# Regrouping attention probabilities through DRAM in six transfers a unit, with the keys dealt in runs of 32

## The chip, the cores and the metric

One core of a Trainium2 chip runs the whole program. The metric is the device time of one execution in microseconds (us). TensorE is called PE in the rows, VectorE DVE, ScalarE ACT, GpSimd POOL, and SyncE SP. SP computes nothing: it waits on semaphores and issues DMAs.

## The reference

A decoder block over x of shape (4, 512, 512). Every matrix product is done in three passes on a high and a low part of each float32 factor.

```python
x = x + attention(layernorm(x))        # 16 heads, latents of 128 and 384
x = x + cross_attention(layernorm(x), ctx_1024)
x = x + experts(layernorm(x))          # 8 routed experts, top 2, and a shared one

# attention, for each head h and batch b (512 queries, 512 keys):
scores = einsum('bqhd,bkhd->bhqk', q, k) * scale
probs = softmax(scores, axis=-1)
attn = einsum('bhqk,bkhd->bqhd', probs, v).reshape(b, s, H * D)
output = attn @ W_O.T + W_O_b
```

Only the way the attention's `probs` are transposed between the softmax and the product with v is touched.

## The kernel before

**Stages.** First the latents are projected (`projections`, four batches in the order 2, 3, 0, 1): keys' latents stay in SBUF as `ckvT` (128 latent rows by 2048 tokens, high and low) and, transposed through `turn(b)` on PE, as `ckv`; the queries' latents are stored to DRAM (`cq_dram`) and loaded back unit by unit. Then comes the attention loop, then cross attention, then the experts.

**The attention loop.** A unit is one head of one batch; there are 64 (`UNITS`), heads in pairs within each batch, eight units to a lap (`LAP`). Each engine runs its own program of iterations `u`, kept in step by semaphores alone; several units are in flight. In iteration `u`:

- PE computes the scores of unit u+1 in four tiles of 128 queries (3 matmuls each, in banks 0 and 1 in turn), the query projection of unit u+2 (9 matmuls), the product with v of unit u-2 (12) and two tiles of the output projection (12).
- DVE takes the row maximum of each score tile (`negmax`), turns one 32-by-32-block tile of unit u-1 (`turn_block(s)`, from `regroup` into `block_t`), scales the result of unit u-3 (`mix_f`), and makes the low parts of q and the additions into `resid`.
- ACT makes `probs` = exp(score tile) and the high parts; POOL makes low parts.
- SP moves `probs` of unit u into `regroup`, so that a 128-by-128 transpose can be done as 32-by-32 block transposes: the query rows of quadrant g (32 partitions) and the key group a have to swap places. It also sends the 512 inverse row sums through DRAM (`inverse_sums`) and broadcasts them to all partitions (`inv_row`).

Iterations with u%8 of 4 to 7 also fold weights of the next head pair on PE (`fold`): M into `m_sb` (4 and 6), N into `n_sb` (5 and 7), and the next iteration's query projection waits for them.

Both `probs` and `regroup` have two slots. ACT may write `probs` of unit u+1 only when unit u-1 has left that slot (the wait on `regrouped`), and SP may write `regroup` only when DVE has turned unit u-2 (`blocks_turned`). A last item: `sorted_dram`, used by the experts much later, must be zero; SP stores one 256 KB tile of zeros in each of 56 iterations.

**Inner order of the keys.** Block tile j takes every fourth key of each group of 128 (`(k j)`, k outer), so the transpose reads `regroup` at a stride of four elements; `turn(b)` on PE reads `ckvT` at the same stride so that v's rows have the same order.

Of the kernel before, what the change touches and what calls it, by code (L numbers as in the profile page):

```python
# [28 lines left out]
P = 128  # L29
# [35 lines left out]
def decoder_kernel(nc, x, proj_w, proj_b, heads_w, uq_b, uv_b, o_b, ctx_t, qk_w, qk_b,  # L65
# [4 lines left out]
    routed_dram = sorted_dram  # L70
    inv_dram = nc.dram_tensor("inverse_sums", [2, P * QT], F32, kind="Internal").ap()
    cq_dram = nc.dram_tensor("cq_latents", [B, P, 2 * KQ * S], F32, kind="Internal").ap()

    with ExitStack() as life:
# [44 lines left out]
        xn1 = sb("xn1", [P, QT, D], F32, early)  # L119
        early.close()  # L120
# [95 lines left out]
        turned = sem("turned")  # L216
        turned_high = sem("turned_high")
# [7 lines left out]
        regrouping = sem("regrouping")  # L225
        inv_storing = sem("inv_storing")
# [300 lines left out]
        def _(sp):  # L527
# [14 lines left out]

            sp.wait_ge(ob_zero, 1)
# [4 lines left out]
            for b in range(B):  # L548
                sp.wait_ge(proj_split, proj_no["latent", b, KQ])
                sp.dma_start(cq_dram[ORDER[b]], f32(cqT[:, b % 2])).then_inc(cq_spilled[b % 2], 16)  # L550
                if b == 1:
                    sp.wait_ge(fold_split, 4)
                    load_head("M", 2)
                    load_head("N", 2)
            sp.wait_ge(zero_ready, 1)

            def iteration(u, lap):
                if has(u):
                    slot = u % 2
                    sp.wait_ge(exp_done, QT * (u + 1) + lap * (QT * LAP))  # L560
                    sp.sem_inc(regrouping, 1)
                    hold(sp, blocks_turned, QT * (u - 1) + lap * (QT * LAP))
                    for d in range(G):
                        for g in range(G):
                            a = (g + d) % G
                            sp.dma_start(regroup[32 * a:32 * a + 32, slot, g], probs[32 * g:32 * g + 32, slot, a]).then_inc(regrouped[slot], 16)  # L566
                    sp.wait_ge(rowinv_ready, u + 1 + lap * LAP)
                    sp.sem_inc(inv_storing, 1)
                    hold(sp, inv_loaded[slot], 16 * (u // 2) + lap * (16 * LAP // 2))
                    sp.dma_start(inv_dram[slot].rearrange("(p t) -> p t", t=QT), rowinv[:, QT * slot:QT * slot + QT]).then_inc(inv_stored[slot], 16)  # L570
                if has(u - 1):
# [5 lines left out]
                if 0 <= u < UNITS - LAP:  # L577
                    sp.dma_start(sorted_dram[bass.ds((u + lap * LAP) * P, P), :].rearrange("p (k c) -> p k c", k=KD),  # L578
                                 zero_rows[:].unsqueeze(1).to_broadcast([P, KD, P])).then_inc(zeroed, 16)
# [53 lines left out]
        def _(pool):  # L633
            norms = [0]

            def inverse_std(which=0):
# [10 lines left out]
                               pattern=[[-1, P]], channel_multiplier=1).then_inc(ident_ready, 1)  # L647
            for b in range(B):
                inverse_std()

# [100 lines left out]
        def _(act):  # L751
# [38 lines left out]
            def iteration(u, lap):  # L790
# [8 lines left out]
                for s in range(QT):  # L799
                    if has(u + 1):  # L800
                        n = QT * (u + 1) + s
                        if s == 0 and has(u - 1):
                            act.wait_ge(regrouped[(u - 1) % 2], 16 * G * G * ((u - 1) // 2 + 1) + lap * (16 * G * G * LAP // 2))
# [142 lines left out]
        def _(dve):  # L946
# [86 lines left out]
            def iteration(u, lap):  # L1033
# [3 lines left out]
                def turn_block(j):  # L1037
                    if j == 0:
                        dve.wait_ge(regrouped[w % 2], 16 * G * G * (w // 2 + 1) + lap * (16 * G * G * LAP // 2))
                    hold(dve, pt_low, QT * (w - 1) + j + 1 + tiles if w else 0)  # L1040
                    dve.transpose(block_t[:, j].rearrange("p (b r) -> p b r", r=32),  # L1041
                                  regroup[:, w % 2].rearrange("p g t (k j) -> p (g t) j k", j=QT)[:, :, j, :]).then_inc(blocks_turned, 1)
# [273 lines left out]
        def _(pe):  # L1316
# [30 lines left out]
            def turn(b):  # L1347
                pe.wait_ge(proj_split, proj_no["latent", b, 0])
# [5 lines left out]
                for part in range(2):  # L1354
                    for t in range(QT):
                        keys = ckvT[:, part, ORDER[b] * S:(ORDER[b] + 1) * S].rearrange("p (k j) -> p j k", j=QT)[:, t]
                        op = pe.transpose(bank[6 + part][:, t * P:(t + 1) * P], f32(keys), ident[:])
# [272 lines left out]
```

## Time and profile before

| | us |
|---|---|
| median of 3 runs | 1616.56 (1609.32, 1616.56, 1616.56) |
| profiled execution | 1608.49 |
| its span, first to last instruction | 1606.9 |
| busy: PE / DVE / ACT / POOL | 1397.2 / 992.7 / 670.6 / 611.2 |
| attention loop | about 107 to 950 |

Busy shares are averages over stages with different limits: PE at 87% of the span is not PE at its limit in the loop. The loop is read from what each engine waits for and from SP's own time, which does not count as busy. The profiled execution's time is 1.6 us more than its span and 8.1 us less than the median.

### The profile page before, as it was taken

How to read it: one execution, taken by the hardware profiler on the slowest of the kernel's cores; microseconds unless marked ns; L12 is line 12 of the kernel's file. 1: busy time of each engine (PE TensorE's matmuls, PEld its weight loads, DVE VectorE, ACT ScalarE, POOL GpSimd, SP SyncE). 2: the span in 40 equal slices, each digit the busy share in tenths (PEclk: the TensorE clock that was granted, in tenths of full speed). 3: DMA queues.
4: the chain of work that ended last, by engine and by line, in shares of the span. 5: the costliest groups of instructions: out<-in, count | busy, mean ns of one | idle time of the engine just before them, and what ended most of it. 6: DMA issues, size and time to landing. Idle time of an engine off the chain costs nothing.

```text
span 1606.9 us, 23677 instructions
## 1 busy us (share of the span) xinstructions
PE 1397.2 (87%) x6662; PEld 1147.4 (71%) x6663; DVE 992.7 (62%) x1631; ACT 670.6 (42%) x1426; POOL 611.2 (38%) x513
## 2 busy tenths in 40 slices
PE   4877888898988888989889957898999999999996
PEld 4755766676766666767666735677899888888995
DVE  5635867777868777778687846765633322332554
ACT  2324545454545454545454533443323443543221
POOL 0003444444544444545444674102270332241332
PEclk9998999999999999999999988998999999999998
DMA  4336676767676767676766440003252344343453
GB/s 160 133 112 196 170 202 169 205 177 198 185 202 174 210 162 211 173 204 182 195 175 188 115 112 14 1 1 121 87 214 83 126 139 168 135 143 115 146 161 104
DMA packets 135967, 239.76 MB, mean 149 GB/s; under 512 B 33041, under 2 KB 61713, under 8 KB 130162
## 3 DMA queue, kind: packets, MB, share of 16 engines
q1 hardware_dynamic: 116194, 138.93, 31.3%
q10 hardware_dynamic: 9648, 57.68, 11.0%
q0 software_dynamic: 10080, 42.61, 7.7%
q8 instruction: 22, 0.36, 0.1%
q14 instruction: 23, 0.19, 0.0%
HBM read 120.49 MB, written 43.12 MB: 102 GB/s over the span
## 4 chain that ended last, share of the span: by engine, by line
SPq 43%; PE 24%; DMA 10%; issue 8%; DVE 7%; ACT 4%; POOL 2%; ACTq 0%; DVEq 0%; POOLq 0%
SPq L566 36%; PE bank L294 7%; PE bank L296 6%; PE bank L295 6%; DMA picked<-sorted_rows,choice_row 4%; DMA rows<-sorted_rows 3%; DMA regroup<-probs 2%; SPq L578 2%; SPq L570 2%; SPq L576 1%; PE bank L1526 1%; DVE block_t L1041 1%; DVE xnT L984 1%; POOL picked L743 1%; DVE xn L969 1%
## 5 line engine op out<-in xcount | busy, mean ns | idle before, releaser
L657 POOL TENSOR_TENSOR pT<-block_t,pT 128x512 fp32r<-128x512 f32 x256 | 328.1, 1289 | 380.3 <-ACT pT L753 380.3
L1041 DVE STREAM_TRANSPOSE block_t<-regroup 128x512 f32<-128x512 f32 x256 | 280.9, 1097 | 122.1 <-DMA regroup<-probs 119.9
L806 ACT ACTIVATE probs<-bank,negmax 128x512 f32<-128x512 f32 x256 | 176.3, 689 | 424.8 <-DVE negmax L1053 246.6
L294 PE MATMUL bank<-ew,xT 128*128 128x352 f32 (+1 forms) x544 | 182.2, 335 | 2.0 <-DVE xT L984 1.8
L1053 DVE TENSOR_REDUCE negmax<-bank 128x1 f32<-128x512 f32 x256 | 173.5, 678 | 14.1 <-PE bank L296 13.8
L296 PE MATMUL bank<-ew,xT 128*128 128x352 f32 (+1 forms) x544 | 176.3, 324 | 0.0
L295 PE MATMUL bank<-ew,xT 128*128 128x352 f32 (+1 forms) x544 | 176.0, 324 | 0.0
L294 PE MATMUL bank<-ckvT,qT 128*128 128x512 f32 x256 | 110.8, 433 | 65.0 <-ACT probs L806 50.0
L753 ACT ACTIVATE pT<-block_t 128x512 fp32r<-128x512 f32 x256 | 158.4, 620 | 3.8 <-PE bank L296 2.9
L702 POOL TENSOR_TENSOR ew<-ew_raw,ew 128x1408 f32 (+5 forms) x29 | 65.4, 2278 | 191.5 <-ACT ew L753 191.4
L294 PE MATMUL bank<-pT,ckv 128*128 128x512 f32 x256 | 112.8, 441 | 18.4 <-POOL pT L657 18.4
L294 PE MATMUL bank<-cqT,m_sb 128*128 128x512 f32 x192 | 83.7, 436 | 50.6 <-DVE n_sb L984 30.2
L294 PEld LDWEIGHTS bank<-ckvT,qT 128*128 128x128 f32 x256 | 49.6, 194 | 99.8 <-ACT probs L806 64.1
L664 POOL TENSOR_TENSOR mixT<-mix_f,mixT 128x512 fp32r<-128x512 f32 x64 | 82.8, 1294 | 95.2 <-ACT mixT L753 95.2
L1270 DVE TENSOR_TENSOR hid<-silu_g,bank 128x352 f32<-128x352 f32 x68 | 35.4, 520 | 134.7 <-ACT silu_g L903 134.7
L294 PE MATMUL bank<-n_sb,mixT 128*128 (+1 forms) x256 | 102.4, 400 | 5.9 <-POOL mixT L664 4.2
L294 PEld LDWEIGHTS bank<-ew,xT 128*128 128x128 f32 x544 | 103.1, 190 | 4.4 <-DVE xT L984 2.5
L295 PE MATMUL bank<-ckvT,qT 128*128 128x512 f32 x256 | 103.7, 405 | 0.0
L296 PE MATMUL bank<-ckvT,qT 128*128 128x512 f32 x256 | 103.6, 405 | 0.0
L295 PEld LDWEIGHTS bank<-ew,xT 128*128 128x128 f32 x544 | 103.4, 190 | 0.0
L295 PE MATMUL bank<-pT,ckv 128*128 128x512 f32 x256 | 103.3, 404 | 0.0
L296 PEld LDWEIGHTS bank<-ew,xT 128*128 128x128 f32 x544 | 102.9, 189 | 0.0
(198 smaller groups left out, 3083.8 us busy)
## 6 DMA issues: line engine op xcount, KB each, us to landing
regroup<-probs SPq DMA_DIRECT2D x1024, 64.0 KB, 2.0
cqT<-cq_latents ACTq DMA_DIRECT2D x30, 1536.0 KB, 8.2
inv_row<-inverse_sums SPq DMA_DIRECT2D x64, 256.0 KB, 3.4
sorted_rows<-zero_rows SPq DMA_DIRECT2D x56, 256.0 KB, 3.7
ew_raw<-gate_up_w POOLq DMA_DIRECT2D x10, 1408.0 KB, 6.0
rows<-sorted_rows SPq DMA_DIRECT2D x36, 256.0 KB
sorted_rows<-y_out ACTq DMA_DIRECT2D x36, 256.0 KB, 2.0
rows<-xn SPq DMA_DIRECT2D x32, 256.0 KB
```

The costliest lines, as they stand in the source:

```text
L294: pe.matmul(acc, lhs[1], rhs[0], start=first, stop=False)
L295: pe.matmul(acc, lhs[0], rhs[1], start=False, stop=False)
L296: return pe.matmul(acc, lhs[0], rhs[0], start=False, stop=final)
L566: sp.dma_start(regroup[32 * a:32 * a + 32, slot, g], probs[32 * g:32 * g + 32, slot, a]).then_inc(regrouped[slot], 16)
L657: pool.tensor_tensor(pT[:, 1, j, :], block_t[:, j], f32(pT[:, 0, j, :]), ALU.subtract).then_inc(pt_low, 1)
L664: pool.tensor_tensor(mixT[:, x // 2 % 2, x % 2, 1, :], mix_f[:], f32(mixT[:, x // 2 % 2, x % 2, 0, :]), ALU.subtract).then_inc(mixT_low, 1)
L702: op = pool.tensor_tensor(ew[0:rws, pos % 2, 1, c0:c1], ew_raw[0:rws, c0:c1], f32(ew[0:rws, pos % 2, 0, c0:c1]), ALU.subtract)
L753: return act.activation(dst, src, ACT.Copy, scale=scale)
L806: act.activation(probs[:, (u + 1) % 2, :, s, :], bank[s % 2][:].rearrange("p (a k) -> p a k", a=G), ACT.Exp, bias=negmax[:, n % 8:n % 8 + ...
L1041: dve.transpose(block_t[:, j].rearrange("p (b r) -> p b r", r=32), regroup[:, w % 2].rearrange("p g t (k j) -> p (g t) j k", j=QT)[:, :, j ...
L1053: dve.tensor_reduce(negmax[:, n % 8:n % 8 + 1], bank[s % 2][:], AX.X, ALU.max, negate=True).then_inc(negmax_ready, 1)
L1270: dve.tensor_tensor(hid[:], silu_g[:], bank[1][:, 0:EH], ALU.mult).then_inc(hid_ready, 1)
```

## The change

- **Two stores in place of sixteen copies.** As soon as two of the four query tiles of unit u have been exponentiated, SP stores them (512 KB, runs of 1 KB) to a new DRAM tensor `probs_dram`; then the other two.
- **Four loads.** After the store of the inverse sums SP waits for both stores to have landed (`probs_stored`) and for the slot of `regroup`, and loads one key group `a` into each quadrant of partitions (256 KB each, runs of 2 KB).
- ACT's wait for a free `probs` slot is now on `probs_stored`.
- **Keys dealt in runs of 32.** Block tile j is now 32 neighbouring keys of each group (`(j k)`), so the DVE transpose reads runs of 32 elements. POOL copies `ckvT` of each batch into a new tile `keys` in that order (two copies a batch), and PE's `turn(b)` waits for and reads `keys`.
- **The zero stores** leave the loop: 14 follow each of the four stores of query latents in the projection stage.

```diff
+                for i in range(FILL * (LAPS - 1) // B * b, FILL * (LAPS - 1) // B * (b + 1)):
+                    sp.dma_start(sorted_dram[i * P:(i + 1) * P, :].rearrange("p (k c) -> p k c", k=KD),
+                                 zero_rows[:].unsqueeze(1).to_broadcast([P, KD, P])).then_inc(zeroed, 16)
...
-                    sp.wait_ge(exp_done, QT * (u + 1) + lap * (QT * LAP))
-                    sp.sem_inc(regrouping, 1)
-                    hold(sp, blocks_turned, QT * (u - 1) + lap * (QT * LAP))
-                    for d in range(G):
-                        for g in range(G):
-                            a = (g + d) % G
-                            sp.dma_start(regroup[32 * a:32 * a + 32, slot, g], probs[32 * g:32 * g + 32, slot, a]).then_inc(regrouped[slot], 16)
+                    for half in range(2):
+                        part = slice(half * QT // 2, (half + 1) * QT // 2)
+                        sp.wait_ge(exp_done, QT * u + 2 * half + 2 + lap * (QT * LAP))
+                        sp.sem_inc(regrouping, 1)
+                        if half == 0:
+                            hold(sp, regrouped[slot], 16 * G * (u // 2) + lap * (16 * G * LAP // 2))
+                        sp.dma_start(probs_dram[slot].rearrange("a p (t k) -> p a t k", t=QT)[:, :, part, :],
+                                     probs[:, slot, :, part, :]).then_inc(probs_stored[slot], 16)
                     sp.wait_ge(rowinv_ready, u + 1 + lap * LAP)
...
+                    hold(sp, blocks_turned, QT * (u - 1) + lap * (QT * LAP))
+                    sp.sem_inc(regrouping, 1)
+                    sp.wait_ge(probs_stored[slot], 32 * (u // 2 + 1) + lap * (32 * LAP // 2))
+                    for a in (0, 2, 1, 3):
+                        sp.dma_start(regroup[32 * a:32 * a + 32, slot].rearrange("p g t k -> p g (t k)"),
+                                     probs_dram[slot, a].rearrange("(g r) x -> r g x", g=G)).then_inc(regrouped[slot], 16)
...
-                    sp.dma_start(sorted_dram[bass.ds((u + lap * LAP) * P, P), :].rearrange("p (k c) -> p k c", k=KD),
-                                 zero_rows[:].unsqueeze(1).to_broadcast([P, KD, P])).then_inc(zeroed, 16)
...
+                pool.wait_ge(proj_split, proj_no["latent", b, 0])
+                hold(pool, turned, 2 * b)
+                for part in range(2):
+                    pool.tensor_copy(keys[:, part].rearrange("p (j a k) -> p a j k", j=QT, a=G),
+                                     f32(ckvT[:, part, ORDER[b] * S:(ORDER[b] + 1) * S]).rearrange("p (a j k) -> p a j k", j=QT, a=G)
+                                     ).then_inc(keys_dealt, 1)
...
-                                  regroup[:, w % 2].rearrange("p g t (k j) -> p (g t) j k", j=QT)[:, :, j, :]).then_inc(blocks_turned, 1)
+                                  regroup[:, w % 2].rearrange("p g t (j k) -> p (g t) j k", j=QT)[:, :, j, :]).then_inc(blocks_turned, 1)
...
-                        keys = ckvT[:, part, ORDER[b] * S:(ORDER[b] + 1) * S].rearrange("p (k j) -> p j k", j=QT)[:, t]
-                        op = pe.transpose(bank[6 + part][:, t * P:(t + 1) * P], f32(keys), ident[:])
+                        op = pe.transpose(bank[6 + part][:, t * P:(t + 1) * P], keys[:, part, t * P:(t + 1) * P], ident[:])
```

SP's program at the end of the projections and for the first two units of the loop, before (names are destination and source, then the shape of one transfer):

```order
L550 DMA cq_latents<-cqT 128x3072 x2
L533 DMA pack<-heads_w 128x512
L533 DMA pack<-heads_w 128x640
L550 DMA cq_latents<-cqT 128x3072 x2
L566 DMA regroup<-probs 32x512 x16
L570 DMA inverse_sums<-rowinv 128x4
L578 DMA sorted_rows<-zero_rows 512x1x128
L566 DMA regroup<-probs 32x512 x16
L570 DMA inverse_sums<-rowinv 128x4
L576 DMA inv_row<-inverse_sums 128x512
L578 DMA sorted_rows<-zero_rows 512x1x128
```

The same place of the changed program:

```order
L555 DMA cq_latents<-cqT 128x3072
L557 DMA sorted_rows<-zero_rows 512x1x128 x14
L537 DMA pack<-heads_w 128x512
L537 DMA pack<-heads_w 128x640
L555 DMA cq_latents<-cqT 128x3072
L557 DMA sorted_rows<-zero_rows 512x1x128 x14
L555 DMA cq_latents<-cqT 128x3072
L557 DMA sorted_rows<-zero_rows 512x1x128 x14
L572 DMA regrouped_probs<-probs 128x4x256 x2
L577 DMA inverse_sums<-rowinv 128x4
L582 DMA regroup<-regrouped_probs 32x4x512 x4
L589 DMA inv_row<-inverse_sums 128x512
```

A full unit had 19 DMAs (16 + 3) on SP's queue and has 8; the third and fourth stores of query latents now stand behind 14 zero stores each.

POOL's program in the projection stage of the changed kernel, where before there were only the four `rstd` rows:

```order
L651 TENSOR_TENSOR rstd<-vareps,neg_half 128x4 x2
L666 COPY keys<-ckvT 128x4x4x32 x2
L651 TENSOR_TENSOR rstd<-vareps,neg_half 128x4
L666 COPY keys<-ckvT 128x4x4x32 x2
L651 TENSOR_TENSOR rstd<-vareps,neg_half 128x4
```

Two copies a batch are added, behind the next batch's `rstd`.

## Rows read from the trace of the kernel before

**Rows 1.** The page: the chain that ended last, by line, share of the span.
```profile
SPq L566 36%; PE bank L294 7%; PE bank L296 6%; PE bank L295 6%; DMA picked<-sorted_rows,choice_row 4%; DMA rows<-sorted_rows 3%; DMA regroup<-probs 2%; SPq L578 2%; SPq L570 2%; SPq L576 1%; PE bank L1526 1%; DVE block_t L1041 1%; DVE xnT L984 1%; POOL picked L743 1%; DVE xn L969 1%
```

**Rows 2.** Timeline of SP's queue for one unit: start, us, line, operation.
```profile
241.41 10.05 SPq L566 DMA_DIRECT2D regroup<-probs  x16
251.65 0.44 SPq L570 DMA_DIRECT2D inverse_sums<-rowinv  x1
252.22 0.37 SPq L576 DMA_DIRECT2D inv_row<-inverse_sums  x1
252.81 0.63 SPq L578 DMA_DIRECT2D sorted_rows<-zero_rows  x1
253.64 10.78 SPq L566 DMA_DIRECT2D regroup<-probs  x16
```

**Rows 3.** DVE's groups, whole span: busy us, mean ns, idle before by releaser.
```profile
L1041 DVE STREAM_TRANSPOSE block_t<-regroup 128x512 f32<-128x512 f32 x256 | 280.9, 1097 | 122.1 <-DMA regroup<-probs 119.9 <-POOL pT L657 1.8
L1072 DVE TENSOR_TENSOR resid<-resid,bank 128x512 f32<-128x512 f32 x128 | 84.6, 661 | 19.9 <-PE bank L296 18.5
L1061 DVE TENSOR_TENSOR mix_f<-bank,inv_row 128x512 f32<-128x512 f32 x64 | 66.3, 1036 | 0.0
```

**Rows 4.** Window of one lap: us, engines' busy us, PEclk, DMA share, GB/s.
```profile
234.00:342.36 108.36, 94.29 (x382) 72.92 (x381) 81.47 (x114) 52.05 (x116) 51.04 (x41) 0.95 0.67 187
```

**Rows 5.** Two of its eight iterations: PE, PEld, DVE, ACT, POOL busy.
```profile
292.43:306.28 13.85, 13.19 (x53) 10.48 (x53) 10.48 (x16) 6.67 (x15) 6.00 (x5) 0.88 0.63 154
...
332.07:342.36 10.29, 10.29 (x46) 8.32 (x45) 9.37 (x15) 6.29 (x14) 6.41 (x6) 1.00 0.87 253
```

**Rows 6.** DVE's waits within that lap: us in total, times, longest.
```profile
DVE block_t L1041 <- DMA regroup<-probs: 16.1, 5, 5.9
```

**Rows 7.** Timeline around the end of an N fold.
```profile
501.45 0.69 DVE L1072 TENSOR_TENSOR resid<-resid,bank 128x512 f32<-128x512 f32 x1
502.37 1.23 DVE L994 SCALAR_TENSOR_TENSOR ob_sum<-pack,uvb,ob_sum 128x512 f32<-128x512 f32 x1 [0.23 <-ACT n_sb L753]
503.52 0.68 DVE L984 SCALAR_TENSOR_TENSOR n_sb<-bank,n_sb 128x512 f32 x1
504.25 0.79 PE L294 MATMUL bank<-cqT,m_sb 128*128 128x512 f32 x1 [2.14 <-DVE n_sb L984]
```

**Rows 8.** PE's waits behind the two M folds of the lap.
```profile
278.81 0.51 PE L294 MATMUL bank<-cqT,m_sb 128*128 128x512 f32 x1 [1.56 <-DVE m_sb L984]
306.42 0.51 PE L294 MATMUL bank<-cqT,m_sb 128*128 128x512 f32 x1 [0.66 <-DVE m_sb L984]
```

**Rows 9.** The page: DMAs: KB each, median us from issue to landing.
```profile
regroup<-probs SPq DMA_DIRECT2D x1024, 64.0 KB, 2.0
cqT<-cq_latents ACTq DMA_DIRECT2D x30, 1536.0 KB, 8.2
inv_row<-inverse_sums SPq DMA_DIRECT2D x64, 256.0 KB, 3.4
```

**Rows 10.** Windows: copies alone; weight loads alone; zeros and copies; first loads.
```profile
112.00:116.00 4.00, 3.05 (x12) 2.17 (x12) 1.90 (x4) 0.78 (x2) 0.00 (x0) 1.00 0.45 109
33.00:38.00 5.00, 5.00 (x25) 4.06 (x24) 3.05 (x5) 1.52 (x3) 0.00 (x0) 1.00 0.34 118
119.50:120.50 1.00, 0.65 (x2) 0.56 (x3) 1.00 (x2) 0.29 (x2) 0.00 (x0) 0.50 0.93 259
10.00:18.00 8.00, 1.94 (x8) 1.57 (x8) 4.47 (x13) 1.19 (x2) 1.05 (x1) 1.00 1.05 387
```

**Rows 11.** The page: ACT's DMA queue: packets, MB, share of 16 engines.
```profile
q10 hardware_dynamic: 9648, 57.68, 11.0%
```

**Rows 12.** Entry of the loop, and POOL's costliest group of the page.
```profile
90.75 0.33 SPq L550 DMA_DIRECT2D cq_latents<-cqT  x1
95.87 0.69 ACT L819 ACTIVATE qT<-bank,qb_now 128x512 fp32r<-128x512 f32 x1 [5.44 <-DMA cq_latents<-cqT]
...
L657 POOL TENSOR_TENSOR pT<-block_t,pT 128x512 fp32r<-128x512 f32 x256 | 328.1, 1289 | 380.3 <-ACT pT L753 380.3
```

## What the change will do, forecast before its run

> **What bounds the kernel now.** I read the chain that ended last first, since PE's 87% says nothing of a single stage. 36% of the span stands under L566, SP's issue of the 64 KB copies [rows 1]: the chain runs through a queue, not an engine. SP's timeline shows why. For one unit the 16 copies take 10.05 us to issue, and three more DMAs follow; the next unit's copies begin 12.23 us after (253.64 - 241.41) [rows 2]. Over a lap a unit takes 108.36 / 8 = 13.5 us [rows 4]. DVE pays for it: it stands idle 119.9 us before its transposes, for the DMAs that fill `regroup` [rows 3], 16.1 us of it in this lap [rows 6].
>
> What comes next when that wait goes? In the iteration 332.07 to 342.36, which had neither a fold nor a wait for `regroup`, PE is busy for all of its 10.29 us and DVE for 9.37 [rows 5]. So 10.29 us is PE's floor. A lap without the waits is 108.36 - 16.1 = 92.3 us, of which 8 x 10.29 = 82.3 are that floor and 10.0 the four folds: their matmuls, and PE's waits behind them, 2.14 us after an N fold [rows 7] and 1.56 and 0.66 after M folds [rows 8].
>
> **The change part by part.** The sum is made against the profiled 1608.5 us. The median of the runs shown is 1616.6, 8 us above; two of the three runs stand there.
>
> *SP's queue.* 16 x 0.63 us (10.05 / 16) and a zero store go, six DMAs come. At 0.63 us each they are 3.8, with 0.8 for `inverse_sums` and `inv_row` 4.6 us a unit [rows 2]. SP stops being a bound. What decides instead is a chain: last exp of unit u, second store landed, four loads issued and landed, first transpose. It may last one iteration, 10.29 us, and about 1 us more (an estimate: a row maximum stands ahead of the transpose on DVE), 11.3 us. Its cost: a 1536 KB store landed in 5.1 us (95.87 - 90.75) [rows 12], so 512 KB, a third, should take 3.2 us by taking off the bytes at the first loads' 387 GB/s [rows 10] (1.05 MB less is 2.7; I take 3.2 for sharing the engines). The loads: three further issues, 1.9 us, and the last one's landing, 3.4 us like `inv_row`'s 256 KB [rows 9]: 5.3. Together with 0.1 to start 8.6 us, 2.7 us inside what is allowed. All 119.9 us of waits go [rows 3].
>
> ACT's wait is for the stores alone now, which is earlier still: nothing. What SP does while it waits for `probs_stored` holds up `inv_row` of unit u-1 and the next unit's first store, neither wanted for several us.
>
> *The transpose.* No row has it at runs of 32. The nearest speak clearly: two DVE operations of the same shape, `resid` with everything contiguous, 661 ns, and `mix_f`, which reads `inv_row` at a stride of four floats, 1036 ns [rows 3]. The transpose reads at that stride too and takes 1097. I take 0.65 us, between 0.55 and no change at 1.10. The Trainium skill (SBUF — State Buffer, Door 1: The DMA port swizzle) gives the same cause: accesses within one 16-byte line run at full rate, each step to a new line pays. The trace agrees by those 661 and 1036 ns.
>
> 4 x 0.45 = 1.8 us a unit leaves DVE, but PE's floor hides nearly all of it. Behind an N fold PE waits for resid, ob_sum and n_sb, 0.69 + 1.23 + 0.68 us after the last output matmul [rows 7], with no transpose among them: this wait stays. The M waits of 1.56 and 0.66 [rows 8] should both come to about 0.6, and a few tenths go elsewhere: 1.5 us a lap, 7 laps with folds, -10 us. If the transpose keeps its 1.10 us this term is gone and no more.
>
> *Zeros before the loop.* A zero store was hidden in the loop and cost SP 0.63 us a unit, counted above. Now 14 stand behind each store of query latents, 8.9 us of issues. Their bytes, 14 x 0.262 MB = 3.67 MB, take 13 us at about 280 GB/s (259 GB/s at a share of 0.93 [rows 10]). The last store of query latents, issued at 90.75, has the previous 14 ahead of it in the queue, and ACT's first loop instruction waits for exactly that store [rows 12]. The queue's backlog, three stores of 4 us and 28 zero stores after 57.6, reaches about 95 to 96 instead of 91: +4 us. The last 14 then stand ahead of the first `probs` stores: +1. I book +5, between 0 (if they keep pace with their issue) and +12.
>
> *Keys.* Two copies a batch on POOL, at most its two-input 1.29 us each [rows 12]. They lie beside the batch's three remaining latents, 36 matmuls or some 8 us. Nothing; without that cover 4 x 2.6 = 10 us.
>
> *DMA engines.* I count in us of all 16 engines (share x time). Before, a unit has 0.67 x 108.36 / 8 = 9.1 [rows 4]. The 16 copies are 0.45 x 10.05 = 4.5 of it; weight loads give 0.34 x 5 us for 0.59 MB, 2.9 us a MB; zeros with copies 0.93 us for 0.259 MB, 3.6 a MB, so a zero store is 0.9 [rows 10]. ACT's large transfers cost 0.110 x 1606.9 us for 57.68 MB, 3.1 a MB, over the whole span [rows 11]. The loads of 2 KB runs are like the weights': 1.05 MB x 2.9 = 3.0. The stores of 1 KB runs lie between: x 3.4 = 3.6. After: 9.1 - 4.5 - 0.9 + 3.0 + 3.6 = 10.3 us in a unit of about 11.3, a share of 0.91 against 0.67. That is tight: the fullest iteration before had 0.87 [rows 5], but the first loads held 1.05 for 8 us [rows 10]. ACT's 1536 KB loads come every second unit and took 8.2 us beside the copies [rows 9]; there the chain will sometimes pass 11.3. DVE's new slack takes up one or two us of it. I book +5.
>
> *PE's clock.* After waits it fell: 0.88 in an iteration that began just after PE had idled behind an N fold, 1.00 in the plain one [rows 5]. There DVE hid it; PE now bounds. 0.12 x 13.85 = 1.7 us a lap at most, +5 for the loop.
>
> **Sum.** -119.9 - 10 + 5 + 5 + 5 = -115, so 1608.5 - 115 = 1494 us. A mean unit of the loop goes from some 13 to about 11.3 us.
>
> **The rivals.**
>
> *A. The chain is late in every second unit.* ACT's load and the first store share the engines with the loads. For it: 8.2 us landings [rows 9] and the share of 0.91. Against it: 2.7 us of reserve. With both transfers slow, 5.1 us for the store and 8.2 for the loads, a chain is 13.3 and its unit 12.3; if that happens in two of three units, the mean unit is 12.0: 60 x 0.7 = +42 less the 5 booked, 1531 us. The Trainium skill (DMA: Bandwidth & Descriptors, Anatomy of one DMA — SWDGE (gpsimd) path) speaks for such a chain: about 2 us fixed per transfer, mostly until DRAM confirms its last byte, then bytes at 436 GB/s. By its figures, given for the other issue path, the chain has an estimated 3.2 us for the store and 4.4 for 1 MB of loads, under my 8.6, so it leaves the sum alone.
>
> *B. The large transfers are as costly per byte as the small copies* (4.5 us a MB at their share of 0.45, [rows 10]). Then a unit has 9.1 - 4.5 - 0.9 + 9.4 = 13.1 us of DMA work, and at a share of 0.87 it lasts 15.1: slower, by 60 x 2 = 120 us, some 1730. It turns slower when the DMA work of a unit passes 0.87 x 13 = 11.3 us. Against it: each copy gave an engine only two packets of 2 KB, so the per-packet cost stood bare, while the weight loads at the same packet size took 2.9 us a MB.
>
> *C. The waits go, but PE's floor is lower than I think*: the wait after N folds shrinks too, the zeros cost nothing, the clock holds. 1608.5 - 119.9 - 20 = 1469.
>
> *D. The chain becomes the period, near 13 us:* no gain, 1600 to 1617.
>
> **How the numbers follow.** My forecast, 1475 to 1515: 0.52. A and milder DMA limits, 1515 to 1575: 0.27. C: 0.07. D: 0.06, half of it a gain over 0.5%. B and other slower ends: 0.08. A difference within 0.5% (8 us) is no change for this measurement. Faster 0.52 + 0.27 + 0.07 + 0.03 = 0.89, same 0.03, slower 0.08. The range 1470 to 1575 leaves out B, D and most of C, under 2 in 10.
>
> **What would show it.** Right: DVE's wait for `regroup` from 119.9 to under 15 us; transposes of 0.55 to 0.7 us; plain iterations of 10.3 us with PE busy throughout; a DMA share near 0.9 in the loop; SP waiting for `probs_stored` and `exp_done`; ACT's first `qT` at about 100. Wrong: transposes near 1.1 us; loads that land over 7 us after issue, or stores over 5; iterations that alternate between 10.3 and 13 or more.

## The result: 1.1% faster, where 7% was forecast

The changed kernel takes 1595.6 us (median of four runs, 1591.8 to 1596.4), the kernel before 1613.4 (four runs, 1609.3 to 1616.6). The ratio is 0.9886, 95% interval 0.9853 to 0.9919: faster, clear of the noise, but 102 us behind the forecast of 1494 and outside its range.

The page of the kernel after: the span, the busy times, the chain that ended last by engine and by line.
```profile
span 1594.1 us, 23181 instructions
PE 1403.4 (88%) x6662; PEld 1160.5 (73%) x6663; DVE 898.7 (56%) x1631; ACT 670.8 (42%) x1426; POOL 617.4 (39%) x521
PE 44%; DMA 21%; DVE 11%; ACT 9%; issue 9%; SPq 2%; POOL 2%; ACTq 1%; DVEq 1%; POOLq 0%
PE bank L298 14%; PE bank L300 13%; PE bank L299 13%; DMA regroup<-regrouped_probs 7%; DMA regrouped_probs<-probs 7%; DMA picked<-sorted_rows,choice_row 3%; DVE negmax L1071 3%; DMA rows<-sorted_rows 3%; ACT pT L771 2%; SPq L582 1%; PE bank L1543 1%; ACT qT L837 1%; ACT probs L824 1%; DVE xnT L1002 1%; PE bank L1560 1%
```
SP's queue no longer stands in the chain: 36% before under L566 alone [rows 1], 2% now for the whole queue. In its place stand two waits for DMAs, 7% for the stores and 7% for the loads, 14% of 1594 us.

The same page: DVE's transposes (busy us, mean ns, idle before by releaser), ACT's queue, and the DMAs (KB each, median us from issue to landing).
```profile
L1059 DVE STREAM_TRANSPOSE block_t<-regroup 128x512 f32<-128x512 f32 x256 | 179.2, 700 | 101.9 <-DMA regroup<-regrouped_probs 98.0
...
q10 hardware_dynamic: 9648, 57.68, 9.7%
...
regrouped_probs<-probs SPq DMA_DIRECT2D x128, 512.0 KB, 6.8
regroup<-regrouped_probs SPq DMA_DIRECT2D x256, 256.0 KB, 4.2
cqT<-cq_latents ACTq DMA_DIRECT2D x30, 1536.0 KB, 9.2
inv_row<-inverse_sums SPq DMA_DIRECT2D x64, 256.0 KB, 5.5
```
The transposes fell from 1097 to 700 ns as forecast. DVE's wait before them hardly moved: 119.9 us [rows 3] became 98.0, where under 15 was forecast (25.0 of the 98.0 fall before unit 8, where the loop fills). A store lands in 6.8 us at the median, not 3.2. Beside the new traffic `inv_row`'s load takes 5.5 us, after 3.4 [rows 9].

For a measure that leaves the ends of the program out, I take the loop from unit 8 to unit 56, each marked by its reciprocal of the row sums. Windows of both kernels, before and then after: us, busy us of PE, PEld, DVE, ACT and POOL, granted clock, DMA share, GB/s.
```profile
210.34:849.32 638.98, 556.46 (x2280) 428.35 (x2280) 487.76 (x674) 312.39 (x696) 306.14 (x240) 0.97 0.68 189
```
```profile
218.10:845.01 626.91, 557.69 (x2280) 435.71 (x2280) 417.12 (x673) 312.19 (x696) 306.97 (x240) 0.96 0.83 253
```
48 units took 638.98 us and take 626.91: 13.31 us a unit, then 13.06. The forecast had 11.3. PE issues the same 2280 matmuls. The DMA share rose from 0.68 to 0.83. DVE's wait for `regroup` in this window is 87.4 us before and 68.0 after.

PE's waits within that stretch of the kernel after: us in total, times, longest.
```profile
PE bank L298 <- ACT probs L824: 31.1, 10, 5.1
PE bank L298 <- DVE n_sb L1002: 25.7, 12, 2.1
PE bank L298 <- DVE m_sb L1002: 10.2, 12, 1.9
```
The second and third are the folds. I read the first as the regrouping: DVE stands before its transpose (in 19 of the 48 units), so the row maximum behind it and the exp come late, and PE waits for the exp in 10 of 48 units.

**One late unit.** SP's timeline of the kernel after: start, us, line, operation.
```profile
444.18 4.19 SPq L572 DMA_DIRECT2D regrouped_probs<-probs  x2
450.08 0.34 SPq L577 DMA_DIRECT2D inverse_sums<-rowinv  x1
456.86 1.75 SPq L582 DMA_DIRECT2D regroup<-regrouped_probs  x4
458.79 0.34 SPq L589 DMA_DIRECT2D inv_row<-inverse_sums  x1
459.32 0.94 SPq L572 DMA_DIRECT2D regrouped_probs<-probs  x2
...
466.58 1.75 SPq L582 DMA_DIRECT2D regroup<-regrouped_probs  x4
468.51 0.34 SPq L589 DMA_DIRECT2D inv_row<-inverse_sums  x1
469.11 2.83 SPq L572 DMA_DIRECT2D regrouped_probs<-probs  x2
```
The same stretch in the chain that ended last: start, us, what.
```profile
448.00 8.84 DMA regrouped_probs<-probs
...
459.88 6.68 DMA regrouped_probs<-probs
...
467.89 10.34 DMA regroup<-regrouped_probs
```
ACT and DVE at the two ends of these chains, from their timelines.
```profile
444.09 0.37 ACTq L842 DMA_DIRECT2D cqT<-cq_latents  x1
...
447.12 0.69 ACT L824 ACTIVATE probs<-bank,negmax 128x512 f32<-128x512 f32 x1 [1.41 <-DVE negmax L1071]
...
467.65 0.33 ACTq L842 DMA_DIRECT2D cqT<-cq_latents  x1
```
```profile
463.32 0.71 DVE L1059 STREAM_TRANSPOSE block_t<-regroup 128x512 f32<-128x512 f32 x1 [3.92 <-DMA regroup<-regrouped_probs]
...
478.26 0.71 DVE L1059 STREAM_TRANSPOSE block_t<-regroup 128x512 f32<-128x512 f32 x1 [5.75 <-DMA regroup<-regrouped_probs]
```
The last exp ends at 447.8, the first transpose starts at 463.3: a chain of 15.5 us, against 8.6 forecast and 11.3 allowed. Its store was issued 4 us behind ACT's 1536 KB load (444.09) and took 8.84. The loads then took some 6.5 (456.86 to 463.32). In the next unit the store took 6.68; its loads went out at 466.58, then ACT's next 1536 KB load at 467.65 and the following unit's first store at 469.11. The last load landed 10.34 us after its issue.

Windows of those 20 us, columns as above.
```profile
448.00:449.00 1.00, 1.00 (x6) 0.80 (x5) 1.00 (x4) 0.45 (x2) 0.50 (x1) 1.00 1.01 330
456.00:457.00 1.00, 1.00 (x6) 0.82 (x5) 0.80 (x2) 0.16 (x1) 0.97 (x1) 1.00 0.03 5
459.00:463.00 4.00, 4.00 (x19) 3.26 (x18) 0.40 (x1) 1.30 (x3) 2.55 (x2) 1.00 1.01 221
466.00:467.00 1.00, 0.55 (x2) 0.49 (x3) 1.00 (x3) 1.00 (x4) 0.01 (x1) 1.00 0.03 1
```
The engines are full for some microseconds (1.01) and then empty (0.03) while SP waits for the last store's semaphore. Both happen in one chain, and a mean share of 0.83 shows neither. These rows suggest that it takes the collision and the dependence together; the experiments have to tell.

### The profile page after: what moved, and what is told of

It is laid out like the page before. It is cut to its first block, busy times and chain, and to the rows that moved or that the text cites. A ratio compares the mean times of both kernels' runs of the same rounds, so it can differ in the third digit from the quotient of the medians.

```text
span 1594.1 us, 23181 instructions
## 1 busy us (share of the span) xinstructions
PE 1403.4 (88%) x6662; PEld 1160.5 (73%) x6663; DVE 898.7 (56%) x1631; ACT 670.8 (42%) x1426; POOL 617.4 (39%) x521
## 4 chain that ended last, share of the span: by engine, by line
PE 44%; DMA 21%; DVE 11%; ACT 9%; issue 9%; SPq 2%; POOL 2%; ACTq 1%; DVEq 1%; POOLq 0%
PE bank L298 14%; PE bank L300 13%; PE bank L299 13%; DMA regroup<-regrouped_probs 7%; DMA regrouped_probs<-probs 7%; DMA picked<-sorted_rows,choice_row 3%; DVE negmax L1071 3%; DMA rows<-sorted_rows 3%; ACT pT L771 2%; SPq L582 1%; PE bank L1543 1%; ACT qT L837 1%; ACT probs L824 1%; DVE xnT L1002 1%; PE bank L1560 1%
## 5 line engine op out<-in xcount | busy, mean ns | idle before, releaser
L1059 DVE STREAM_TRANSPOSE block_t<-regroup 128x512 f32<-128x512 f32 x256 | 179.2, 700 | 101.9 <-DMA regroup<-regrouped_probs 98.0
L682 POOL TENSOR_TENSOR mixT<-mix_f,mixT 128x512 fp32r<-128x512 f32 x64 | 82.8, 1293 | 183.1 <-ACT mixT L771 183.1
L720 POOL TENSOR_TENSOR ew<-ew_raw,ew 128x1408 f32 (+5 forms) x29 | 65.4, 2280 | 191.9 <-ACT ew L771 191.9
L298 PE MATMUL bank<-pT,ckv 128*128 128x512 f32 x256 | 114.1, 446 | 12.6 <-POOL pT L675 12.6
L1090 DVE TENSOR_TENSOR resid<-resid,bank 128x512 f32<-128x512 f32 x128 | 86.0, 673 | 62.9 <-PE bank L300 62.9
L298 PE MATMUL bank<-cqT,m_sb 128*128 128x512 f32 x192 | 82.3, 429 | 43.0 <-DVE n_sb L1002 30.2
L298 PEld LDWEIGHTS bank<-ew,xT 128*128 128x128 f32 x544 | 103.1, 189 | 4.4 <-DVE xT L1002 2.5
L299 PE MATMUL bank<-pT,ckv 128*128 128x512 f32 x256 | 104.9, 410 | 0.0
L300 PE MATMUL bank<-pT,ckv 128*128 128x512 f32 x256 | 103.6, 405 | 0.0
```

The lines of the kernel that those rows point to most:

```text
L298: pe.matmul(acc, lhs[1], rhs[0], start=first, stop=False)
L299: pe.matmul(acc, lhs[0], rhs[1], start=False, stop=False)
L300: return pe.matmul(acc, lhs[0], rhs[0], start=False, stop=final)
L682: pool.tensor_tensor(mixT[:, x // 2 % 2, x % 2, 1, :], mix_f[:], f32(mixT[:, x // 2 % 2, x % 2, 0, :]), ALU.subtract).then_inc(mixT_low, 1)
L720: op = pool.tensor_tensor(ew[0:rws, pos % 2, 1, c0:c1], ew_raw[0:rws, c0:c1], f32(ew[0:rws, pos % 2, 0, c0:c1]), ALU.subtract)
L1090: dve.tensor_tensor(resid[:, t, :], resid[:, t, :], bank[6 + m % 2][:], ALU.add).then_inc(out_added, 1)
```

## Experiments

Diffs are against the kernel after unless "before" is said; lines that only follow from the edit (slot counts in waits) are left out. "A unit" is the mean over units 8 to 56, from the same kind of window as above, read from one profiled execution. The four totals of one version lie up to 15 us apart, which over the loop is about 0.25 us a unit, so smaller differences between two units say little by themselves. Where no ratio is given, the total isn't compared: with other values in the attention, the routed part behind the loop gets other work.

**Undo one half, or do one half.** Does the transpose's time count at all? The kernel after with the old order of keys:
```
-  regroup[:, w % 2].rearrange("p g t (j k) -> p (g t) j k", j=QT)[:, :, j, :]
+  regroup[:, w % 2].rearrange("p g t (k j) -> p (g t) j k", j=QT)[:, :, j, :]
```


> The changed kernel with the old order of keys: the transpose and turn(b) read at a stride of four floats again and POOL's copies into keys are gone. Chain theory (the period of a unit is set by store, wait and load of the probabilities, and by PE in fold iterations): transposes go back from 0.70 to 1.10 us, and the time moves by less than 8 us from the changed kernel's 1595. Rival, the 102 us of transposing taken from DVE are what made the change faster at all: 1608 or more.

Ratio to before 0.9871 (0.9843 to 0.9899), 1591.7 us; a unit 12.95 us. The transposes are back at 1095 ns and cost nothing, as expected. They take DVE 101.1 us more; 30.0 of these had been its wait for the loads (68.0 us instead of 98.0), and the rest had been other idle time.

And the other half alone: before, with the new key order and its two POOL copies a batch, and the 16 copies kept.
```
-  regroup[:, w % 2].rearrange("p g t (k j) -> p (g t) j k", j=QT)[:, :, j, :]
+  regroup[:, w % 2].rearrange("p g t (j k) -> p (g t) j k", j=QT)[:, :, j, :]
```


> The kernel before (16 direct copies a unit, zeros in the loop) with only the new order of keys: transposes read runs of 32. If SP's issue of 19 DMAs a unit bounds it, as the forecast said, the time stays within 5 us of the kernel before, DVE's wait for regroup growing by what the transposes give up (from 120 to 150 us or more). Rival: DVE bounded too, then some 10 to 25 us faster.

1.0039 (1.0020 to 1.0058), 1615.8 us: no gain but a loss of 0.4%, whose cause no run shows. The transposes take 701 ns, and DVE's wait for the copies grew from 119.9 to 162.5 us, 42.6 of the 101.6 us saved on transposes, with the rest idle elsewhere.

So the new order of keys is not where the 1.1% came from. Two parts are left, the regrouping through DRAM and the zero stores' move out of the loop, and no run separates them. The move took 56 issues of 0.63 us [rows 2] off the queue that bound the loop, 35 us by that estimate and more than the 18 us measured. Whether the hop through DRAM gained anything by itself is therefore not shown.

**The dependence and the collision, each taken away alone.** First the dependence: the same stores and the same loads, but the loads read a DRAM tensor that was filled with zeros before the loop, so they wait for no store. All bytes stay.
```
-  sp.wait_ge(probs_stored[slot], 32 * (u // 2 + 1) + lap * (32 * LAP // 2))
   for a in (0, 2, 1, 3):
       sp.dma_start(regroup[32 * a:32 * a + 32, slot].rearrange(...),
-                   probs_dram[slot, a].rearrange("(g r) x -> r g x", g=G))
+                   still_dram[slot, a].rearrange("(g r) x -> r g x", g=G))
```


> The changed kernel with the four loads reading a DRAM tensor of zeros stored once ahead of the loop, so that they need not wait for this unit's stores; bytes in the loop are the same (the result is that of zero probabilities, so only the loop is compared; the entry costs some 10 us more). If the order store, then load makes the period: waits for regroup under 20 us and a unit of 11.6 us or less, DMA share up to 0.9. If the DMA engines' throughput makes it: the unit stays above 12.5 us, with a share of 0.83 or more.

Its window over the 48 units, and its two waits of PE in it.
```profile
215.69:790.01 574.32, 540.73 (x2280) 427.12 (x2280) 420.24 (x674) 312.62 (x696) 308.01 (x240) 0.98 0.87 276
...
PE bank L300 <- DVE n_sb L1007: 25.7, 12, 2.1
PE bank L300 <- DVE m_sb L1007: 7.9, 12, 0.7
```
A unit takes 574.32 / 48 = 11.96 us, more than the 11.6 expected, but DVE doesn't wait for `regroup` once in this window (the whole run has 21.9 us of it, nearly all where the loop begins). The DMA share is 0.87 and 276 GB/s, both above the kernel after's: the engines can carry this traffic in 11.96 us a unit. Stores still land in 5.9 us, loads in 5.0 and the 1536 KB loads in 8.1; that is harmless once nothing waits for the sum. Of PE's waits only the folds' are left. Of the 52.6 us between this stretch and the kernel after's, 17.0 are PE's own (557.7 - 540.7 for the same matmuls, at a clock of 0.96 against 0.98) and 35.6 are waits.

The loss has its place in a lap of eight units. Averaged over the six laps, the eight intervals between reciprocals are 12.7, 10.5, 10.5, 10.5, 11.6, 13.8, 12.5 and 13.8 us here, and 12.4, 10.5, 13.1, 11.4, 16.5, 14.0, 12.8 and 13.8 in the kernel after. Nearly all of it (2.6, 0.9 and 4.9 us) lies in three of eight units; the others differ by less than 0.3 us.

Then the collision: the chain stays, ACT's load of query latents shrinks from 1536 to 256 KB (the rest of `cqT` keeps old values).
```
-  act.dma_start(f32(cqT[:, visit % 2]), cq_dram[visit % B])
+  act.dma_start(f32(cqT[:, visit % 2])[:, 1, KQ - 1], cq_dram[visit % B][:, (2 * KQ - 1) * S:])
```


> The changed kernel with ACT's loads of query latents cut from 1536 to 256 KB (the other five sixths keep old values, which changes the routing later, so only the attention loop is compared: mean interval of DVE's reciprocals over 48 units, 13.31 us before and 13.06 changed). If collision with ACT's loads makes the stores and loads late: store landing falls from 6.8 to under 5 us, waits for regroup from 98 to under 30 us, the unit to 11.6 us or less. If the serial chain of store and load is late by itself: the unit stays above 12.5.

Its window over the 48 units.
```profile
203.72:778.03 574.31, 540.74 (x2280) 427.16 (x2280) 420.28 (x673) 312.60 (x696) 307.94 (x240) 0.98 0.75 221
```
11.96 us a unit again, to the hundredth, with the dependence in place; the stores land in 5.6 us (under 5 was expected), and DVE's wait falls to 20.3 us in the whole run. The expected 11.6 was too low in both experiments, for the reason given next; the direction is the one expected. PE's busy time is the same with these probabilities and with the zeros above, so the zeros aren't what made it shorter. So neither the dependence alone nor the traffic alone costs anything: the chain is late only together with the 1536 KB loads. Together they cost 13.06 - 11.96 = 1.10 us a unit, some 66 us over 60 units.

And 11.96 is a floor from something else. Is it DVE? The kernel without the dependence, with the old key order on top:


> The version whose loads read zeros stored ahead of the loop (no wait for this unit's stores), with the old order of keys, transposes of 1.10 us. It isolates what the shorter transpose is worth where regroup is never late; only the loop is compared. If TensorE is the floor with either transpose: 11.96 us a unit, give or take 0.1. If VectorE bounds the fold iterations, as the forecast's 1.5 us a lap had it: 12.15 us or more.

```profile
216.33:788.92 572.59, 539.14 (x2280) 426.65 (x2280) 492.31 (x674) 312.40 (x696) 306.79 (x240) 0.98 0.86 277
```
11.93 us with DVE 72 us busier (492.31 against 420.24, the transposes at 1096 ns). As expected in the first case, the floor isn't set by how busy DVE is, and the transpose isn't part of it. It is PE's: 540.73 us busy and 33.6 us of waits behind the folds.

**Can the collision be moved?** Replace ACT's load by two of 768 KB, one per unit:
```
+  act.dma_start(f32(cqT[:, visit % 2, 0]), cq_dram[visit % B][:, :KQ * S]...)   # odd q
+  act.dma_start(f32(cqT[:, visit % 2, 1]), cq_dram[visit % B][:, KQ * S:]...)   # even q
```


> The changed kernel with each 1536 KB load of query latents cut in two of 768 KB, issued in neighbouring iterations, all bytes kept. If it is the burst of these loads that makes one chain in two late, waits for regroup fall from 98 to 30 to 60 us and the time to 1545 to 1575. If it is the bytes and not the burst: no more than 5 us from 1595.

1.0033 (1.0009 to 1.0056), 1617.2 us; a unit 13.43. Stores now land in 8.3 us at the median, DVE waits 164.3 us. It is 1.5% slower than the kernel after, which neither case had expected: a load now goes out in each unit instead of every second one.

Or let SP issue it behind the four loads of `regroup` (ACT's own load is taken out):
```
+  if has(u + 2) and u % 2 and (u + 2) // 2 + 2 < VISITS:
+      sp.wait_ge(att_product, split_no("Q", u + 2, lap))
+      sp.dma_start(f32(cqT[:, visit % 2]), cq_dram[visit % B]).then_inc(...)
```


> The changed kernel with the 1536 KB loads of query latents issued by SP, in its own queue behind the four loads of an odd unit, instead of by ACT in the middle of an iteration; all bytes kept. If the collision with the loads makes them late and the order of a queue is kept, loads land sooner and the next unit's stores later: the time between 1570 and 1600. If no place in the queue helps, because store, wait and load plus 4 us of latents do not fit into a unit: 1600 or more.

0.9862 (0.9826 to 0.9899), 1592.6 us, a unit 12.90, DVE's wait 94.0 us: inside the expected 1570 to 1600, but not to be told from the kernel after. Behind the loads it meets the next unit's stores, which land in 7.1 us.

**The loads' shape and the wait between.** Each load of `regroup` writes 32 partitions. Here each writes all 128, with the same bytes (and the rows in the wrong places):
```
-  for a in (0, 2, 1, 3):
-      sp.dma_start(regroup[32 * a:32 * a + 32, slot]..., probs_dram[slot, a].rearrange("(g r) x -> r g x", g=G))
+  for g in (0, 2, 1, 3):
+      sp.dma_start(regroup[:, slot, g]..., probs_dram[slot, g])
```


> The changed kernel with the four loads going to all 128 partitions each (same bytes, same runs of 2 KB, but rows land in wrong places, so only the loop is compared). If loads to 32 partitions are slow because of how few partitions they reach, the four land in 4.5 us or less where they took 6.4 (456.9 to 463.3), waits for regroup fall under 50 us and the unit under 12.5 us. If not, the unit stays at 13.06 give or take 0.15.

```profile
213.57:828.58 615.01, 554.82 (x2280) 430.83 (x2280) 417.12 (x674) 312.11 (x696) 306.80 (x240) 0.97 0.77 256
```
The same bytes take a share of 0.77 instead of 0.83, a load lands in 3.6 us instead of 4.2, and a unit takes 12.81: 0.25 us of the 1.10. DVE still waits 87.6 us. The result lies between the two cases expected. It rests on one execution, whose total of 1581.0 us, with as many PE instructions, is 10.8 us below the fastest of the kernel after. The Trainium skill (SBUF — State Buffer, Door 1: The DMA port swizzle) says that bandwidth depends on how many of the 16 SBUF ports a transfer's partitions reach, and by its map 32 in a row reach 8. The trace agrees in direction: in the unit shown, with narrow loads and the next stores in flight, the engines were at 1.01 while 221 GB/s moved (459.00 to 463.00), and also at 1.01 while stores and ACT's load moved 330 (448.00).

The other shape: load the first half of the query tiles as soon as the first store has landed, 8 loads of 128 KB instead of 4 of 256.
```
+  for half in range(2):
+      sp.wait_ge(probs_stored[slot][half], ...)
       for a in (0, 2, 1, 3):
+          sp.dma_start(regroup[32 * a:32 * a + 32, slot, :, part]..., probs_dram[slot, a]...[:, :, cols])
```


> The changed kernel with each half of the query tiles loaded as soon as its own store has landed (8 loads of 128 KB a unit in runs of 1 KB, bytes as before). If what is late is the serial chain from the second store, it now has half of the loads behind it: waits for regroup fall from 98 us to under 60 and the time to 1560 to 1585. If the first half's loads only take rate from the second half's store: within 8 us of 1595.

0.9748 (0.9711 to 0.9784), 1574.3 us; a unit 12.80. The serial chain is shorter and the time 1.4% below the kernel after, as expected; DVE still waits 82.8 us, where under 60 was expected.

**Without the hop through DRAM.** In the kernel before, 36% of the chain was SP's issues [rows 1]. Keep the 16 direct copies, put the zeros ahead of the loop as the change does, and give four copies a unit to ACT:
```
-  for d in range(G):
+  for d in range(3):
...
+  for i in range(2 * s, min(4, 2 * s + 2)):       # ACT, s = 0 and 1
+      d, g = 3 + i // G, i % G
+      a = (g + d) % G
+      act.dma_start(regroup[32 * a:32 * a + 32, slot, g], probs[32 * g:32 * g + 32, slot, a])
```


> The kernel before with its 16 direct copies shared out (12 on SP, 4 on ACT) and the zero stores moved ahead of the loop: SP has 14 DMAs a unit, some 9 us, and a chain of one transfer instead of two. If the issue of SP was what the kernel before waited for, and 11.96 us is what a unit takes once regroup is never late (as two experiments with less work in the chain showed), the unit falls from 13.31 to 12.0 to 12.2 us and the time to 1535 to 1550. Rival, the direct copies are late for another reason (their own rate): the unit stays above 12.8.

0.9743 (0.9695 to 0.9791), 1576.0 us; a unit 12.86, DVE waits 42.0 us. That is a gain of 2.6%, but the unit was expected at 12.0 to 12.2 and is above the 12.8 of the rival, although the copies still land in 2.0 and 2.1 us. What holds it there wasn't isolated; ACT's issues are the suspect of the next two versions.

Eight on ACT (`range(2)` on SP, three, three and two on ACT):


> The same with 8 copies on SP and 8 on ACT (three in each of the first steps of an iteration). If ACT has room the time is as with 4 copies or up to 10 us better, since copies end sooner; if ACT's issues delay its exponentials, each costing some 0.6 us ahead of work that VectorE and TensorE wait for, it is 10 to 40 us slower than with 4.

0.9832 (0.9796 to 0.9869), 1585.8 us. That is 9.8 us slower than with four, at the edge of the second case expected. No wait for `regroup` is left at all, and yet a unit is 12.86: its plain iterations last 11.1 to 11.4 us instead of 10.5. ACT's idle time behind nothing but its own program grew with the issues. Before `mixT` it was 12.1 us in the window of 48 units with four issues on ACT, and with eight:
```profile
ACT mixT L753 <- issue: 37.5, 26, 1.7
```
That points at ACT as the bound; no run shows it alone.

Four on POOL instead, the engine that is idle longest, again from the kernel before with the zeros ahead of the loop and 12 copies left on SP:
```
+  if s == 0 and has(u):                            # POOL
+      for g in range(G):
+          a = (g + 3) % G
+          pool.dma_start(regroup[32 * a:32 * a + 32, slot, g], probs[32 * g:32 * g + 32, slot, a])
```


> As the version with 12 direct copies on SP and 4 on ACT, but the 4 on POOL, at the start of each iteration, behind one low part. POOL is busy 6.4 us of an iteration; 4 issues of 0.6 to 1 us fit. If the unit of 12.86 us there was ACT's issues in front of its exponentials, the unit is 12.2 to 12.5 here and the time 1545 to 1565. If POOL's low parts come late for TensorE's product with v, or its copies land late: 1575 or more.

0.9746 (0.9709 to 0.9782), 1570.4 us; a unit 12.57. The time lies between the two cases expected, and the ratio is that of the ACT version (0.9743): with the old order of keys no difference shows between the two engines. The units, 12.86 and 12.57, come from the slowest execution of the one and the fastest of the other. The new key order on top of the ACT version and of the POOL version:


> The version with 12 direct copies on SP and 4 on ACT, and the new order of keys (transposes in 0.70 us). If VectorE's time counts once regroup is seldom late: 8 to 20 us faster than 1576. If it does not, as in the two kernels where the transpose alone was changed: within 5 us of 1576, or a few us slower.

0.9705 (0.9665 to 0.9745), 1568.0 us, a unit 12.70: 8 us less than its parent, but the two intervals overlap, so it is not settled.


> Direct copies, 12 on SP and 4 on POOL, zeros ahead of the loop, and the new order of keys: the two best parts together. The transpose gave 0.5% with ACT's copies; if it does so here, 1560 to 1566 and a ratio of 0.966 to 0.971. If POOL's copies and the shorter transposes do not add up, 1570 or more.

0.9622 (0.9590 to 0.9654), 1551.3 us, the fastest and better than either case expected: 2.7% under the kernel after. The interval lies clear of its parent's, so here the contiguous transpose is worth 1.3%. It also lies clear of that of the ACT version with the same order of keys, so with this order POOL is the better place for the four copies. Its page and window:
```profile
L1064 DVE STREAM_TRANSPOSE block_t<-regroup 128x512 f32<-128x512 f32 x256 | 179.2, 700 | 48.7 <-DMA regroup<-probs 48.1
...
regroup<-probs SPq DMA_DIRECT2D x768, 64.0 KB, 2.3
...
regroup<-probs POOLq DMA_DIRECT2D x256, 64.0 KB, 2.3
```
```profile
205.25:798.20 592.95, 544.51 (x2280) 424.56 (x2280) 417.90 (x674) 311.98 (x696) 398.68 (x432) 0.98 0.65 182
```
A unit takes 12.35 us at a DMA share of 0.65. Each copy lands in 2.3 us and waits for no other transfer. What is left to 11.96 is 0.39 us: in this window DVE still waits 34.6 us for `regroup`, in 12 of 48 units, always the same two of a lap, the same two in which the kernel before (60.7 of its 87.4 us) and the kernel after (54.5 of 68.0) wait most.

## Why the prediction was wrong, step by step

**SP's queue stops being the bound: right.** 36% of the chain became 2%. How much of that relief is the hop's and how much the zero stores' is open, as said above.

**The chain: "8.6 us, 2.7 us inside what is allowed": wrong, and the step that failed.** The store was priced from one transfer with the engines to itself (5.1 us for 1536 KB, scaled to 3.2 for 512), the loads from a 256 KB load beside small copies (3.4). In the changed loop a store is never alone: it landed in 6.8 us at the median and 8.84 in the unit shown, the loads in 4.2 and up to 10.34. The chain shown lasted 15.5 us. By the medians the mis-sized term is the store: 6.8 us against 3.2. The loads' term was near, three issues at 0.44 and a landing of 4.2 being 5.5 us against 5.3. A sum of these is 12.4 us against 8.6, over the 11.3 allowed. Rival A had this mechanism, at 12.3 for a late unit; I priced it with one slow transfer of each kind from the kernel before, where the new stores and loads were not yet in flight beside it. What came is A's mechanism at nearly D's size: a unit of 13.06 and 1595.6 us, where D had near 13 and 1600 to 1617. The Trainium skill's estimate that stood beside it (3.2 us for the store, 4.4 for the loads) failed in the same way.

That neither part alone is enough is shown by two opposite edits that both end at 11.96. Within the collision, the narrow loads' share is 0.25 us of 1.10 (wide loads) and half loads take back 0.26; which of several waiting transfers the engines serve first was not tested.

**"All 119.9 us of waits go": wrong twice.** They didn't go (98.0 are left). And had they gone, the span would not have fallen by as much: in the window with no wait left it fell by 64.7 us (638.98 to 574.32), where DVE had waited 87.4. **"A lap without the waits is 108.36 - 16.1 = 92.3 us": wrong.** With no wait on transfers at all, a lap takes 8 x 11.96 = 95.7 us, 90.1 of them PE busy at a clock of 0.98 and 5.6 behind the folds. Of the 3.4 us a lap between them, 0.43 us a unit, 1.5 lie in the plain part (a plain unit takes 10.48 us with the dependence gone, so 8 x 10.48 = 83.8 and not 82.3) and 1.9 in the four folds, which take the other 11.9 us and not 10.0. I had got the 10.0 by subtracting DVE's waits from the lap, as if each of them delayed PE for its full length. My own row was a warning: PE was busy 94.29 us of that lap [rows 4], more than the 92.3. It was no bound either, since PE's busy time itself fell, to 90.1 a lap, with the clock at 0.98 instead of 0.95. The last 0.2 to the 11.3 was the transpose term. Together 0.66 us a unit, some 40 us. With the chain's 66 that is 106 us in the loop, of which 10 had been booked (DMA engines and clock). Another 5 is the start of the sum, 1608.5 against a median of 1613.4: 106 - 10 + 5 = 101, against a miss of 102.

**The plain iteration, 10.3 us: right to 0.2 us.** The first and the last of six iterations from 336.13 on, of the kernel after.
```profile
336.13:346.59 10.46, 10.46 (x46) 8.45 (x46) 8.09 (x14) 6.29 (x15) 6.44 (x5) 1.00 0.81 232
...
399.01:411.32 12.31, 11.66 (x53) 9.27 (x53) 8.79 (x17) 6.67 (x15) 6.00 (x5) 1.00 0.80 238
```
PE is busy for all of the 10.46 us. The iteration with an M fold and no wait takes 12.31.

**The transpose, 0.65 us: right (0.70). Worth 10 us: wrong.** It is worth nothing where the chain decides (old and new order 0.9871 and 0.9886, intervals that overlap), nothing at the floor (11.93 and 11.96), and costs 0.4% in the kernel before. With 12 direct copies on SP and four on ACT it is not settled (0.9743 and 0.9705, intervals that overlap). Only with the four on POOL is it worth 1.3%: one place of five. Why there is not shown: DVE's wait for `regroup` in the window is 34.6 us with it and 31.8 without.

**Zeros, +5: the mechanism wrong, the size not separated.** The first `qT` was forecast at 100.
```profile
92.70 15.19 SPq L557 DMA_DIRECT2D sorted_rows<-zero_rows  x14
```
```profile
97.62 0.69 ACT L837 ACTIVATE qT<-bank,qb_now 128x512 fp32r<-128x512 f32 x1 [5.63 <-DMA cq_latents<-cqT]
```
It came at 97.62, 1.75 us after that of before [rows 12], but not because of the queue's backlog. The store of query latents ahead of it was issued at 92.32, 1.57 us later than before, and then landed in 5.3 us, as before (5.1). What was late was the projection in front of it: from 75 to 85 us PE's granted clock was 0.80 and 0.86, where it was 1.00 before, and `ckvT` came 1.56 us later (82.41 against 80.85). PE had been busy 3.08 of the first 5 us, 3.17 before; why the clock fell in this trace only is not shown. And the last 14 zeros took SP 15.19 us to issue, not 8.9, so the first `probs` store followed at 108.45; before, the first copies went out at 107.11. Unit 8's reciprocal is 7.8 us behind (218.10 against 210.34), chain delays included.

**DMA work, 10.3 us a unit: near.** 0.83 x 13.06 = 10.8 us. Tight, as said, but not the bound: 0.87 is carried at 11.96 a unit.

**The clock, +5: too large against the kernel before.** PE's busy time in the window rose by 1.2 us (556.46 to 557.69, at 0.97 and 0.96). Of the 17.0 us that separate it from the version without the dependence, at 0.98, 15.7 were in the kernel before already.

## What to carry to other kernels

A chain of transfers is priced with everything that will be in flight beside it: here the 512 KB store landed in twice the 3.2 us estimated from its bytes, and the loop became a chain again although the queue that had bound it was relieved. Subtracting one engine's wait doesn't give the time without it; compare the result with what the bounding engine was busy in the same stretch (94.29 us of a lap against a supposed 92.3), and measure the floor by feeding the consumer from data that is already there. When issues on one queue are the bound, try sharing them with another queue before a hop through DRAM is added: both with the zeros moved and the contiguous transpose, the hop gave 0.9886 and four copies on POOL 0.9622. And when a change has three parts, run each alone: here the move of the zero stores was not.

## What the hardware showed beside that

- The same 512 KB store: 6.8 us beside 1536 KB loads, 5.6 when these are 256 KB. Two loads of 768 KB, one each unit, were worse for it (8.3 us) than one of 1536 KB each second unit.
- A zero store costs SP 0.63 us where one stands alone [rows 2] and 15.19 / 14 = 1.08 us where fourteen follow one another, so an issue cost read off one row doesn't hold for a row of issues. The new loads took 1.75 / 4 = 0.44 us each, where I had counted 0.63.
- On POOL the issue of a DMA counts as busy time: in the fastest version's window POOL is busy 398.68 us against 306.14 before, for 192 more instructions, 0.48 us each.
